# Attention output turned by TensorE instead of VectorE, with a new order of steps

## The chip, the cores and the metric

The kernel runs on one core of one Trainium2 chip. The time is device microseconds of one launch. Before the change three runs took 1088.64, 1089.55 and 1085.87 us, the median is 1088.64 us. The profiled execution is the one of 1088.64 us; its span in the trace is 1086.8 us, so 1.8 us lie around it.

The engines: TensorE (PE) multiplies and, with an identity matrix as one operand, turns a tile around (a transpose); it writes only to PSUM. VectorE (DVE) and ScalarE (ACT) read PSUM and SBUF. GpSimd (POOL) does small elementwise work here, and SyncE (SP) issues all DMAs.

## The reference, cut to what matters

Sixteen batch items go through two layers one after the other: self attention and cross attention with 16 heads of 16, an MLP with 1024 hidden features, and then a second layer of single-head attentions.

```python
def attention(x, ctx, wq, wk, wv, wo):      # x: (B, 256, 256)
    q = (x @ wq).reshape(B, S, NH, HD)      # NH = HD = 16
    k = (ctx @ wk).reshape(B, Skv, NH, HD)  # Skv: 256 (self), 77 (cross)
    v = (ctx @ wv).reshape(B, Skv, NH, HD)
    scores = einsum('bqhd,bkhd->bhqk', q, k) * HD ** -0.5
    attn = softmax(scores)
    out = einsum('bhqk,bkhd->bqhd', attn, v).reshape(B, S, NH * HD)
    return out @ wo

h = x + attention(rmsnorm(x), rmsnorm(x), ...)      # "sa"
h = h + attention(rmsnorm(h), context, ...)         # "ca"
h = h + (silu(hn @ wg) * (hn @ wu)) @ wd            # "mlp", hn = rmsnorm(h)
# second layer: LayerNorms, attention of h on the context, 256 -> 4 -> 256 with GELU,
# attention of the result on itself, gammas and residuals
```

All is float32. A product of two float32 matrices is made from three products of rounded parts (hi·hi, lo·hi, hi·lo), so each transposed activation is kept as a `hi` tile, written by ACT as a copy, and a `lo` tile, written by DVE as the difference.

## The kernel before, in words

One item is cut into named steps, such as `qk.sa`, `S.sa.3` or `gu.5`, and a step has a part on several engines. For each engine the table `ORDER` (lines 48 to 74) writes one row of steps; the engine's program runs this row again and again. The number behind the `@` says by how many items the step is ahead of or behind the row's index, so a row holds steps of up to ten items at once: a software pipeline written by hand. Nothing is reordered on the chip: each engine does its row in order, and a step that waits holds up all behind it. `run` (line 382) unrolls the rows at the start and at the end, and loops in between.

The steps that matter here, for `sa` and `ca` each:

- `S` (PE L993) makes the scores for the maxima, into a two-buffer PSUM `ring`; DVE reduces them (L770 for sa, L775 for ca). `maxT` (PE L1000, ACT L621) turns the negated maxima, and SP sends them by DMA into a row of the packed operands.
- `E` (PE L1013) makes the scores again, less the maximum, into the same ring, and ACT takes the exponential (L631).
- `pv` (PE L1027) multiplies the probabilities with the values, into the single PSUM buffer `od`. Each group of 32 partitions holds one head: 16 outputs and the row sum in the 16 others.
- `o` (DVE L786): a `transpose` of `od` in blocks of 32x32, from [partition, 512] to `oS`. `oT` (DVE L791, L794, L797): the reciprocal of the sums, the division into `at`, and a second block transpose back to `atS`, a view of `oS`.
- `aT` (ACT L638, DVE L801): the `hi` and `lo` parts of the result, in `atT`.
- `wo` (PE L932) is the product with the output weights, and DVE adds the residual (L813).

A PSUM tile of `ring` is used by PE steps in turn: their position in PE's row, modulo two, says which of the two buffers a step gets. `reuse` (line 343) makes a step wait until the step before it on the same buffer has been read. There are 35 users of the ring in a row, an odd number, so the last of one row and the first of the next share a buffer. A second ring, `mring`, serves the MLP (`gu`, PE L932, DVE L819 and L821), the second layer and the MLP's transposes. `dnp` (PE L1058) accumulates the down product in `down_ps`.

Other names of the prediction: `T` are transposes of normalised activations (PE L940, ACT L587, DVE L748), `xn` the normalisation (DVE L743), `cT` the transpose of the context (PE L947, ACT L595, DVE L753), `s2` the score product of the last attention (PE L1122), `pv2` its second product (PE L1134), `nCT` a transpose of the second layer (PE L1068, ACT L672), `qk` and `v` the projections (PE L932). GELU (ACT L685) and the exponential (ACT L631) need different tables of ACT, so there is a table load for each in every item. The weights come in at the start: `wl` is SP's load, `ws` the split in ACT and DVE; they do nothing for later items.

## Time and profile before

| | |
|---|---|
| runs | 1085.87, 1088.64, 1089.55 us |
| profiled execution | 1088.64 us, span 1086.8 us |
| busy over the span | PE 947.9, DVE 744.7, ACT 592.1, POOL 253.9 us |
| one item in the steady part (305 to 717 us, seven times) | 58.80 us |
| busy in such a stretch, mean | PE 56.18, DVE 45.46, ACT 35.94, POOL 15.28 us |
| TensorE clock granted | mean 0.946 of full speed; 1.00 in the steady part |
| DMA | 62.50 MB on the queue that SP issues to, 17.6% of the 16 engines' span |

The chain of work that ended last is by engine PE 68%, DVE 16%, issue 7%, ACT 6%. Matmuls are pipelined: the length that the trace gives a matmul is from its start to its end in the array, and the next can start before; what a matmul costs PE is the distance between starts.

### The profile page before, as it was taken

The page shows a single profiled execution, that of the slowest core. Times are in us where ns is not written, and L with a number is a line of the kernel's source. Part 1 is how long each engine was busy: PE and PEld are TensorE (multiplying, and loading weights), DVE is VectorE, ACT ScalarE, POOL GpSimd, SP SyncE. Part 2 cuts the span into 40 slices and gives each one's busy share as a digit, 9 for nine tenths or more (in the row PEclk, how much of TensorE's full clock was granted, in tenths as well). Part 3 has the DMA queues.
Part 4 walks back from the last instruction along what each step waited for, and adds up shares of the span by engine and source line. Part 5 has one row for each costly group of instructions (what it writes and reads, how often), then busy time and mean ns, then how long its engine had stood idle before and what let it go on. Part 6 is the DMA issues. An engine that isn't in the chain of part 4 may idle for free.

```text
span 1086.8 us, 21930 instructions
## 1 busy us (share of the span) xinstructions
PE 947.9 (87%) x8172; PEld 778.3 (72%) x8172; DVE 744.7 (69%) x1607; ACT 592.1 (54%) x1254; POOL 253.9 (23%) x306
## 2 busy tenths in 40 slices
PE   2457889899989999999999998999999999998854
PEld 1435577777878777878787787877787878787752
DVE  3534565768777777778796877777777878665542
ACT  4142436474757565665657475756566564745332
POOL 4000011112223131313131222313131313231332
PEclk9776779999999999999999999999999999999786
DMA  5311203020212121121212011212212111010000
GB/s 168 106 51 57 92 27 97 31 74 24 63 69 65 69 64 69 54 78 54 78 37 73 31 58 69 66 69 65 70 56 79 55 70 42 25 36 17 13 11 10
DMA packets 68866, 63.61 MB, mean 59 GB/s; under 512 B 17156, under 2 KB 64173, under 8 KB 68784
## 3 DMA queue, kind: packets, MB, share of 16 engines
q1 hardware_dynamic: 68784, 62.50, 17.6%
q8 instruction: 53, 0.87, 0.3%
q14 instruction: 29, 0.24, 0.1%
HBM read 16.18 MB, written 4.19 MB: 19 GB/s over the span
## 4 chain that ended last, share of the span: by engine, by line
PE 68%; DVE 16%; issue 7%; ACT 6%; DMA 1%; POOL 1%; SPq 1%; ACTq 0%; DVEq 0%; POOLq 0%
PE ring L932 16%; PE mring L932 16%; PE od L1027 9%; DVE mx_sa L770 7%; PE ring L1013 6%; PE down_ps L1058 5%; PE ring L993 4%; PE mring L1122 3%; ACT probs L631 2%; DVE xn_a L743 2%; PE ring L940 2%; PE mring L1068 2%; PE mring L1085 1%; DVE l_buf L890 1%; DVE oS L786 1%
## 5 line engine op out<-in xcount | busy, mean ns | idle before, releaser
L631 ACT ACTIVATE probs<-ring 128x1024 f32<-128x1024 f32 (+1 forms) x192 | 192.3, 1024 | 42.9 <-PE ring L1013 40.5
L770 DVE TENSOR_REDUCE mx_sa<-ring 128x4 f32<-128x1024 f32 x128 | 152.2, 1215 | 16.8 <-PE ring L993 16.8
L502 POOL TENSOR_TENSOR hidT_lo<-hid,hidT_hi 128x256 fp32r<-128x256 f32 x128 | 96.1, 751 | 244.7 <-ACT hidT_hi L654 244.7
L819 DVE SCALAR_TENSOR_TENSOR hid<-hid,mring 128x256 f32<-128x256 f32 x128 | 53.3, 417 | 77.5 <-ACT hid L646 77.5
L993 PE MATMUL ring<-pk_sa 63*128 63x256 f32 x512 | 67.2, 345 | 29.5 <-DVE mx_sa L770 15.0
L646 ACT ACTIVATE hid<-mring 128x256 f32<-128x256 f32 x128 | 48.9, 382 | 59.5 <-PE mring L932 54.4
L993 PEld LDWEIGHTS ring<-pk_sa 63*128 63x128 f32 x512 | 41.1, 199 | 56.1 <-issue 16.7
L1058 PE MATMUL down_ps<-down_hi,hidT_hi 128*128 128x256 f32 x256 | 78.1, 305 | 0.0
L786 DVE STREAM_TRANSPOSE oS<-od 128x512 f32<-128x512 f32 x64 | 45.9, 717 | 44.5 <-PE od L1027 44.1
L1058 PE MATMUL down_ps<-down_lo,hidT_hi 128*128 128x256 f32 x256 | 72.2, 282 | 0.0
L1058 PE MATMUL down_ps<-down_hi,hidT_lo 128*128 128x256 f32 x256 | 71.8, 281 | 0.0
L1027 PE MATMUL od<-probs,vz_sa 128*32 128x256 f32 x1024 | 71.6, 399 | 0.1
L661 ACT ACTIVATE l_buf<-mring 128x512 f32<-128x512 f32 (+1 forms) x48 | 25.2, 525 | 75.9 <-PE mring L1068 59.5
L775 DVE TENSOR_REDUCE mx_ca<-ring 128x4 f32<-128x308 f32 x128 | 53.8, 474 | 18.1 <-PE ring L993 18.1
L932 PE MATMUL mring<-hT_m_hi,gate_hi 128*128 128x256 f32 x256 | 62.9, 328 | 2.9 <-DVE hT_m_lo L748 2.2
L1013 PE MATMUL ring<-pk_sa 64*128 64x256 f32 x512 | 58.3, 328 | 7.3 <-ACT probs L631 3.4
L654 ACT ACTIVATE hidT_hi<-hid 128x256 fp32r<-128x256 f32 x128 | 53.2, 416 | 14.0 <-DVE hid L821 7.4
L821 DVE SCALAR_TENSOR_TENSOR hid<-hid,mring 128x256 f32<-128x256 f32 x128 | 53.8, 421 | 4.4
L1013 PEld LDWEIGHTS ring<-pk_sa 64*128 64x128 f32 x512 | 38.1, 195 | 25.8 <-ACT probs L631 7.5
L498 POOL TENSOR_TENSOR mlp_rstd<-mlp_meansq,half_neg 128x2 f32<-128x2 f32 x16 | 11.0, 689 | 191.1 <-DVE mlp_meansq L737 191.1
L1058 PEld LDWEIGHTS down_ps<-down_hi,hidT_hi 128*128 128x128 f32 x256 | 48.3, 189 | 5.7 <-issue 3.1
L932 PE MATMUL mring<-hT_m_lo,gate_hi 128*128 128x256 f32 x256 | 52.1, 286 | 0.0
(234 smaller groups left out, 2555.4 us busy)
## 6 DMA issues: line engine op xcount, KB each, us to landing
pk_sa<-qkT SPq DMA_DIRECT2D x96, 256.0 KB, 2.7
qpk_ca<-qkT SPq DMA_DIRECT2D x48, 256.0 KB, 2.7
x_sb<-x SPq DMA_DIRECT2D x16, 256.0 KB, 2.7
...
```

Of the source, the lines that this page charges most:

```text
L502: nc.gpsimd.tensor_tensor(hidT[1][:, m % HID, :], hid[:, m % 2, :], hidT[0][:, m % HID, :].bitcast(F32), ALU.subtract).then_inc(S["hidlo"] ...
L631: nc.scalar.activation(granule(g, tag)[0:rows_, i0:i0 + 2, :, :].rearrange("p i h t -> p h i t"), ring_tile(("E", tag, k))[0:rows_].rearra ...
L770: nc.vector.tensor_reduce(mx[tag][:, :, :, k].rearrange("p q h -> p h q"), ps[:].rearrange("p h (q t) -> p h q t", t=T), AX_X, ALU.max).th ...
L775: nc.vector.tensor_reduce(mx[tag][:, :, half, 2 * C * (k % 2) + k // 2:2 * C * (k % 2) + k // 2 + C + 1:C].rearrange("p q i -> p i q"), v, ...
L786: nc.vector.transpose(oS[:, c].rearrange("p h t -> p (h t)"), od[:].rearrange("p h t -> p (h t)")).then_inc(S[tag, "o"].sem, 1)
L819: nc.vector.scalar_tensor_tensor(out=hid[:, m % 2, :], in0=hid[:, m % 2, :], scalar=1.0, in1=ps[:, 0:T], op0=ALU.add, op1=ALU.mult).then_i ...
L821: nc.vector.scalar_tensor_tensor(out=hid[:, m % 2, :], in0=hid[:, m % 2, :], scalar=0.5, in1=ps[:, T:2 * T], op0=ALU.mult, op1=ALU.mult).t ...
L932: last = mm(outs, left(a, k % chunks), right(b, k % chunks), start=(k == 0), stop=(k == total - 1))
L993: last = mm(ps[:, half, col:col + kw], qpk[tag][r, slot, q * P:(q + 1) * P], kpk[tag][r, slot, :], start=True, stop=True)
L1013: last = mm(ps[0:rows_, half, u * T:(u + 1) * T], kpk[tag][r, slot, kt * P:kt * P + rows_], qpk[tag][r, slot, :], start=True, stop=True)
L1027: last = mm(od[32 * i:32 * i + 32, half, :], vz[tag][0:rows_, kt, 8 * c + 2 * i + half, :], granule(g, tag)[0:rows_, i, half, :], start=(k ...
L1058: last = mm(down_ps[:, q, :], hidT[a][:, m % HID, q * P:(q + 1) * P], wt["down"][b][:, m, :], start=(m == 0 and q == 0 and k == 0), stop=( ...
```

## The change

The attention output is turned by PE, not by DVE. ACT copies `od` to `oS` as it is (`o`, now in ACT's row). PE turns `oS` with eight 128x128 transposes against the identity into a tile of `ring` (`oT`). DVE takes the reciprocal of the sums and divides, reading this PSUM tile, and writes `at` with the queries on the partitions. PE turns `at` back with four transposes into another tile of `ring` (`aT`), and ACT and DVE make `hi` and `lo` from it. The three block transposes of DVE for each attention (two L786, one L797) are gone. `oS` is now free once `oT` has been made, and `at` once `aT` has. The rows of `sa_wo` and `ca_wo` are permuted on the host before the launch, to the order in which the heads now come.

The ring has 39 users in a row (35 before). One wait of `v.ca` on `cTlo` is left out. The `ORDER` of all five engines is a new one. In the diff the first `out_heads` is ACT's, the second (removed) is DVE's, the third is PE's.

```diff
-        dnp.3@-2 dnp.4@-2 cT.ca@0 nCT@-3 gu.7@-2 E.ca.1@-1 E.ca.2@-1 s2@-3 E.ca.3@-1 pv.ca.0@-1 S.sa.0@1 pv.ca.1@-1 v.ca@0 wo.sa@0 dnp.5@-2 dnp.6@-2 S.sa.1@1
...
+        qk.sa@1 pv.sa.2@0 pv.sa.3@0 E.ca.0@-1 E.ca.1@-1 gu.7@-2 oT.sa@0 E.ca.2@-1 pv.ca.0@-1 nCT@-3 cT.ca@0 aT.sa@0 dnp.4@-2 E.ca.3@-1 dnp.5@-2 wo.sa@0
...
-    "ring": (2, users("pe", lambda s: s[0] in ("qk", "v", "wo", "cT", "maxT", "S", "E") or s[0] == "T" and s[1] != "mlp")),
+    "ring": (2, users("pe", lambda s: s[0] in ("qk", "v", "wo", "cT", "maxT", "S", "E", "oT", "aT") or s[0] == "T" and s[1] != "mlp")),
...
-    "oS": (1, users("dve", lambda s: s[0] == "o" and s[2] == 0)),
+    "oS": (1, users("act", lambda s: s[0] == "o" and s[2] == 0)),
...
-                "oS": lambda: [(S[tag, "atlo"], 1)],
-                "at": lambda: [(S[tag, "at"], 1)],
+                "oS": lambda: [(S[tag, "oT"], 1)],
+                "at": lambda: [(S[tag, "aT"], 1)],
...
+            def out_heads(n, tag, c):
+                act.wait_ge(S[tag, "pv"].sem, S[tag, "pv"].at(n, (QT if tag == "sa" else 1) * (c + 1)))
+                if c == 0:
+                    reuse(act, "oS", ("o", tag, 0), n)
+                nc.scalar.activation(oS[:, c], od[:], ACT.Copy).then_inc(S[tag, "o"].sem, 1)
+
             def attended(n, tag):
-                act.wait_ge(S[tag, "at"].sem, S[tag, "at"].at(n, 1))
+                act.wait_ge(S[tag, "aT"].sem, S[tag, "aT"].at(n, 1))
                 reuse(act, "atT", ("aT", tag), n)
-                nc.scalar.activation(atT[0][:], atS, ACT.Copy).then_inc(S[tag, "athi"].sem, 1)
+                nc.scalar.activation(atT[0][:].rearrange("p c t -> p (c t)"), ring_tile(("aT", tag))[:, 0, :], ACT.Copy).then_inc(S[tag, "athi"].sem, 1)
...
-            def out_heads(n, tag, c):
-                nc.vector.transpose(oS[:, c].rearrange("p h t -> p (h t)"), od[:].rearrange("p h t -> p (h t)")).then_inc(S[tag, "o"].sem, 1)
-
             def normalise(n, tag):
-                heads = oS[:].rearrange("p c h (b e) -> p (c h) b e", e=32)
-                dve.wait_ge(S[tag, "o"].sem, S[tag, "o"].at(n, 2))
+                dve.wait_ge(S[tag, "oT"].sem, S[tag, "oT"].at(n, 1))
+                heads = ring_tile(("oT", tag)).rearrange("p q (h e) -> p (q h) e", e=32)
...
-                nc.vector.transpose(atS.rearrange("p c (b t) -> p b c t", b=QB), at[:]).then_inc(S[tag, "at"].sem, 1)
...
             def v(n, tag):
-                if tag == "ca":
-                    pe.wait_ge(S["cTlo"].sem, S["cTlo"].at(n, 1))
...
+            def out_heads(n, tag):
+                pe.wait_ge(S[tag, "o"].sem, S[tag, "o"].at(n, 2))
+                ps = fill(n, "oT", tag)
+                for c in range(C):
+                    for half in range(2):
+                        for q in range(QT):
+                            k = 2 * c + half
+                            last = nc.tensor.transpose(ps[:, q, k * P:(k + 1) * P], oS[:, c, half, q * P:(q + 1) * P], ident[:])
+                last.then_inc(S[tag, "oT"].sem, 1)
+
+            def attended(n, tag):
+                pe.wait_ge(S[tag, "at"].sem, S[tag, "at"].at(n, 1))
+                ps = fill(n, "aT", tag)
+                for c in range(C):
+                    for q in range(QT):
+                        last = nc.tensor.transpose(ps[:, 0, c * T + q * P:c * T + (q + 1) * P], at[:, q, c * P:(c + 1) * P], ident[:])
+                last.then_inc(S[tag, "aT"].sem, 1)
```

**The cross attention's second half, on PE.** `pk_sa` into `ring` are score products S.sa, `od` is `pv.ca`, `ca_wv` is `v.ca`. Before:

```order
L1013 MATMUL ring<-qpk_ca,kpk_ca 77x256 x4
L348 ISA
L1027 MATMUL od<-probs,vz_ca 32x256 x8
L983 ISA
L348 REGISTER_ALU
L993 MATMUL ring<-pk_sa 128x256 x4
L1020 REGISTER_ALU
L348 ISA
L1027 MATMUL od<-probs,vz_ca 32x256 x8
L932 MATMUL ring<-ca_wv_hi,cT_hi 77x256 x2
L932 MATMUL ring<-ca_wv_lo,cT_hi 77x256 x2
L932 MATMUL ring<-ca_wv_hi,cT_lo 77x256 x2
```

With the change, the new transposes of `sa` stand among the cross attention's E steps:

```order
L1036 MATMUL ring<-ident,oS 128x128 x8
L348 REGISTER_ALU
L1010 MATMUL ring<-qpk_ca,kpk_ca 77x256 x4
L1024 MATMUL od<-probs,vz_ca 32x256 x8
L1130 ISA
L348 ISA
L1084 MATMUL mring<-ident,l_buf 128x128 x4
L943 ISA
L946 MATMUL ring<-ident,ctx_sb 128x77 x2
L348 REGISTER_ALU
L1044 MATMUL ring<-ident,at 128x128 x4
```

`pv.ca.0` is now followed by `nCT`, `cT`, the new `aT.sa` and more, and no longer by one score step and then `pv.ca.1`.

**The end of the row, on ACT.** `qkT` is `qk.sa`, `oS` the new copy `o.sa.1`, `probs` the first exponential of the cross attention. With the change (before, the copy from `od` was not there and the table load followed `qkT`):

```order
L604 ACTIVATE qkT<-ring 128x2x256
L605 ACTIVATE qkT<-ring 128x2x256
L639 ACTIVATE oS<-od 128x512
L631 ACT_TABLE_LOAD
L631 ACTIVATE probs<-ring 77x2x2x256
```

The copy, which waits for `pv.sa.3`, now stands ahead of the table load.

**The score maxima, on DVE.** `hT_m_lo` is the MLP's `T`, `xn_a` the cross attention's normalisation. Before:

```order
L770 TENSOR_REDUCE mx_sa<-ring 128x2x2
L743 TENSOR_SCALAR xn_m<-h,mlp_rstd 128x256 x2
L890 SCALAR_TENSOR_TENSOR l_buf<-mring,srec,bc 128x256 x2
L737 TENSOR_SCALAR ca_meansq<-ca_sumsq 128x2
L770 TENSOR_REDUCE mx_sa<-ring 128x2x2
L748 TENSOR_TENSOR hT_m_lo<-mring,hT_m_hi 128x512
L743 TENSOR_SCALAR xn_a<-h_ca,ca_rstd 128x256 x2
L770 TENSOR_REDUCE mx_sa<-ring 128x2x2 x2
```

With the change:

```order
L776 TENSOR_REDUCE mx_sa<-ring 128x2x2
L749 TENSOR_SCALAR xn_m<-h,mlp_rstd 128x256 x2
L743 TENSOR_SCALAR ca_meansq<-ca_sumsq 128x2
L889 SCALAR_TENSOR_TENSOR l_buf<-mring,srec,bc 128x256 x2
L776 TENSOR_REDUCE mx_sa<-ring 128x2x2
L749 TENSOR_SCALAR xn_a<-h_ca,ca_rstd 128x256 x2
L754 TENSOR_TENSOR hT_m_lo<-mring,hT_m_hi 128x512
L776 TENSOR_REDUCE mx_sa<-ring 128x2x2 x2
```

`xn_a` has moved ahead of `hT_m_lo`; PE's `gu.0` needs `hT_m_lo`.

## Rows read from the trace of the kernel before

**Rows 1.** The page: busy time, PE and its clock in 40 slices, chain of waits

```profile
PE 947.9 (87%) x8172; PEld 778.3 (72%) x8172; DVE 744.7 (69%) x1607; ACT 592.1 (54%) x1254; POOL 253.9 (23%) x306
...
PE   2457889899989999999999998999999999998854
...
PEclk9776779999999999999999999999999999999786
...
PE 68%; DVE 16%; issue 7%; ACT 6%; DMA 1%; POOL 1%; SPq 1%; ACTq 0%; DVEq 0%; POOLq 0%
```

**Rows 2.** Windows: length, busy us of each engine (instructions), clock, DMA

```profile
423.15:481.95 58.80, 56.25 (x512) 46.44 (x510) 45.53 (x100) 35.94 (x77) 15.30 (x18) 1.00 0.19 61
...
sum 411.60, PE 393.23 PEld 325.37 DVE 318.24 ACT 251.60 POOL 106.92; mean PE 56.18 PEld 46.48 DVE 45.46 ACT 35.94 POOL 15.28
```

**Rows 3.** Waits of PE from 305 to 835 us: total, times, longest

```profile
PE ring L947 <- ACT probs L631: 7.9, 9, 1.0
PE ring L940 <- DVE mx_sa L770: 6.1, 9, 0.7
PE ring L993 <- DVE mx_sa L770: 4.6, 9, 0.6
PE od L1027 <- DVE oS L786: 4.1, 9, 0.5
```

**Rows 4.** Timeline of PE: start, length, line, operation, count [idle before <- whom]

```profile
501.75 0.66 PE L940 MATMUL ring<-ident,xn_a 128*128 128x128 f32 x4 [0.63 <-DVE mx_sa L770]
...
508.69 0.66 PE L1068 MATMUL mring<-ident,l_buf 128*128 128x128 f32 x4
509.10 0.36 PE L1058 MATMUL down_ps<-down_hi,hidT_hi 128*128 128x256 f32 x1
...
524.26 1.07 PE L1027 MATMUL od<-probs,vz_sa 128*32 128x256 f32 x16
525.26 0.66 PE L940 MATMUL ring<-ident,xn_a 128*128 128x128 f32 x4
525.67 0.48 PE L932 MATMUL mring<-hT_m_hi,gate_hi 128*128 128x256 f32 x2
525.99 0.40 PE L932 MATMUL mring<-hT_m_lo,gate_hi 128*128 128x256 f32 x2
526.23 0.39 PE L932 MATMUL mring<-hT_m_hi,gate_lo 128*128 128x256 f32 x2
```

**Rows 5.** Line L940, 480 to 550 us: duration in ns min/median/max

```profile
L940 PE MATMUL ring<-ident,xn_a x8: 272/273/328, 501.7 to 525.6; 128*128 128x128 f32 x8
```

**Rows 6.** Lines by form: count | busy, mean ns | idle before, releaser

```profile
L786 DVE STREAM_TRANSPOSE oS<-od 128x512 f32<-128x512 f32 x64 | 45.9, 717 | 44.5 <-PE od L1027 44.1
...
L797 DVE STREAM_TRANSPOSE oS<-at 128x512 f32<-128x512 f32 x32 | 22.8, 711 | 1.1
...
L661 ACT ACTIVATE l_buf<-mring 128x512 f32<-128x512 f32 x32 | 19.1, 598 | 64.3 <-PE mring L1068 59.5 <-PE mring L1110 4.8
```

**Rows 7.** Timeline of ACT around the exponential's table load

```profile
533.23 1.28 ACT L631 ACT_TABLE_LOAD   x1
534.53 1.02 ACT L631 ACTIVATE probs<-ring 77x1024 f32<-77x1024 f32 x1
```

**Rows 8.** Timeline of DVE across the score maxima

```profile
491.50 0.69 DVE L813 TENSOR_TENSOR h<-h_ca,ring 128x512 f32<-128x512 f32 x1 [0.45 <-PE ring L932]
...
498.07 0.68 DVE L748 TENSOR_TENSOR hT_m_lo<-mring,hT_m_hi 128x512 fp32r<-128x512 f32 x1
498.67 1.88 DVE L743 TENSOR_SCALAR xn_a<-h_ca,ca_rstd 128x256 f32<-128x256 f32 x2
500.47 2.34 DVE L770 TENSOR_REDUCE mx_sa<-ring 128x4 f32<-128x1024 f32 x2
```

**Rows 9.** The start: timeline of SP's queue

```profile
29.29 0.37 SPq L421 DMA_DIRECT2D probs<-w_down  x1
...
37.44 4.10 SPq L455 DMA_DIRECT2D pk_sa<-qkT  x6
```

More of the change, by code:

```diff
@@ L67 @@
+        lnstat.nx@-1 ws.10@1 scn@-2 S.ca.0@0 ws.8@2 gu.4@-1 S.ca.1@0 gu.5@-1 S.ca.2@0 S.ca.3@0 maxsplit.ca@0 glo@-2 ws.4@4
     """,
     "pe": """
[L69 to L71 removed]
@@ L72 @@
-        E.sa.7@1 S.ca.1@0 pv.sa.2@1 pT@-2 S.ca.2@0 S.ca.3@0 h4@-2 pv.sa.3@1 T.sa@2 gu.6@-1 maxT.ca@0 dnp.1@-1 f2@-2 qk.sa@2 dnp.2@-1 E.ca.0@0
+        qk.sa@1 pv.sa.2@0 pv.sa.3@0 E.ca.0@-1 E.ca.1@-1 gu.7@-2 oT.sa@0 E.ca.2@-1 pv.ca.0@-1 nCT@-3 cT.ca@0 aT.sa@0 dnp.4@-2 E.ca.3@-1 dnp.5@-2 wo.sa@0
+        S.sa.0@1 pv.ca.1@-1 v.ca@0 oT.ca@-1 s2@-3 aT.ca@-1 S.sa.1@1 dnp.6@-2 dnp.7@-2 wo.ca@-1 S.sa.2@1 p2T@-3 S.sa.3@1 nXT@-2 S.sa.4@1 pv2@-3 S.sa.5@1 v.sa@1
+        T.mlp@-1 S.sa.6@1 S.sa.7@1 gu.0@-1 T.ca@0 gu.1@-1 maxT.sa@1 qk.ca@0 gu.2@-1 E.sa.0@1 E.sa.1@1 gu.3@-1 nFT@-2 dnp.0@-1 E.sa.2@1 E.sa.3@1 pv.sa.0@1
@@ L73 @@
+        sc@-2 E.sa.4@1 E.sa.5@1 pv.sa.1@1 gu.4@-1 E.sa.6@1 S.ca.0@0 gu.5@-1 S.ca.1@0 E.sa.7@1 dnp.1@-1 pT@-2 S.ca.2@0 S.ca.3@0 h4@-2 gu.6@-1 T.sa@2 dnp.2@-1
+        maxT.ca@0 dnp.3@-1 f2@-2
     """,
@@ L314, in freed @@
                                   "E": lambda: (S[tag, "exp"], k + 1), "wo": lambda: (S[tag, "res"], 1),
-                                  "cT": lambda: (S["cTlo"], 1), "maxT": lambda: (S[tag, "mT"], 1)}[name]()],
+                                  "cT": lambda: (S["cTlo"], 1), "maxT": lambda: (S[tag, "mT"], 1),
+                                  "oT": lambda: (S[tag, "at"], 1), "aT": lambda: (S[tag, "atlo"], 1)}[name]()],
                 "od": lambda: [(S[tag, "o"], k // (QT if tag == "sa" else 1) + 1)],
@@ L699, in _ @@
             flat = lambda t: t[:].rearrange("p c t -> p (c t)")
-            run(act, "act", {"ws": split_w, "h1": h1_for_ca, "norm": norm, "T": transposed, "cT": ctx_transposed, "qk": qk, "v": v, "maxT": maxT, "E": exps, "aT": attended, "gu": gu, "hi": hid_hi,
+            run(act, "act", {"ws": split_w, "h1": h1_for_ca, "norm": norm, "T": transposed, "cT": ctx_transposed, "qk": qk, "v": v, "maxT": maxT, "E": exps, "o": out_heads, "aT": attended, "gu": gu, "hi": hid_hi,
                       "nFT": affine("nFT", "nf", nFT, T, "scmm"),
@@ L1161 @@
         arrays[f"w_{n}"] = np.ascontiguousarray(L0(n).reshape(D, C, PAIRS, 2, HD).transpose(0, 1, 3, 4, 2).reshape(D, NH * HD))
+    for n in ("sa_wo", "ca_wo"):
+        arrays[f"w_{n}"] = np.ascontiguousarray(L0(n).reshape(2, NH // 4, 2, HD, D).transpose(0, 2, 1, 3, 4).reshape(NH * HD, D))
     nc = bacc.Bacc("TRN2", target_bir_lowering=False, num_devices=1)
```

46 lines of the change are left out of this document (19 added, 27 removed).

## The prediction, on record before the run

> **What bounds the kernel now.** I began with the page. PE is busy 947.9 of 1086.8 us, and the slices show 8s and 9s from the fifth on, with the clock at full speed in the middle; the chain of waits is 68% PE and 16% DVE [rows 1]. So PE is the bound, and DVE is the bound in places. Next I cut the steady part into stretches of one item each. All seven are 58.80 us long, PE is busy 56.18 us of it on average, DVE 45.46, ACT 35.94, at a granted clock of 1.00, the higher level of 2.4 GHz [rows 2]. 16 x 58.80 is 941 us; the other 146 us of the span are the filling and draining of the pipeline.
>
> PE stands still 58.80 - 56.18 = 2.62 us in an item. The waits name four places, nine times each in 530 us [rows 3]: `cT` (L947) waits 7.9 / 9 = 0.88 us for an exponential, because the ring has an odd number of users and `cT`, first of the row, has the buffer of `E.ca.0`; `T.ca` (L940) 0.68 us and a score step (L993) 0.51 us for DVE's maxima; `pv.ca.1` (L1027) 0.46 us for DVE's transpose of `od`, which has one buffer. Together 2.53 of the 2.62 us. Taking work off DVE can win back only from these, whereas each microsecond given to PE is on the path.
>
> **The change, part by part, for one item.** The sum is made against the profiled execution, 1088.64 us with a span of 1086.8 us; it is also the median of the three runs.
>
> *PE, added.* What a 128x128 transpose costs is read from starts: four of them begin at 508.69, and the next group at 509.10, so 0.41 us for four, 0.1025 us each [rows 4]. The new steps have 8 + 4 = 12 for each attention, 24 in an item: 2.46 us. The operands are of the same size and type, so I take no range for this, apart from changes of kind: behind transposes the first pair of a product takes 0.32 us (525.67 to 525.99) where the next takes 0.24 us (525.99 to 526.23), 0.08 us more [rows 4]. Going through PE's two rows and marking where the kind of matmul changes (transpose, plain float32, rounded product, score in half the rows, pv in column groups), I count 49 changes before and 55 after, but those from transposes to rounded products fall from seven to six and those at score steps stay at 32. I take 0.1 us; the ends are 0 and 6 x 0.08 = 0.48 us.
>
> A rule speaks against reading it so. The Trainium skill, TensorE: Matmul & The Clock Gate, Part 4: PE-mode transpose, has a 128x128 transpose at about 275 ns inside a kernel. The trace agrees on the length of one, 273 ns in the median [rows 5], and differs on the cost, as the starts are 0.1025 us apart. By the page's figure laid end to end the sum would get 6.6 us an item in place of 2.46 us, an estimate from that page.
>
> *DVE, removed.* Four L786 at 0.717 us and two L797 at 0.711 us [rows 6]: 4.29 us, so DVE goes from 45.5 to about 41.2 us in an item. The division and reciprocal stay, now reading PSUM; other DVE operations of that size that read PSUM take the same 0.68 us (L748 at 498.07 [rows 8]). DVE is not the bound over an item, so this is worth only what it takes from PE's waits.
>
> *ACT, added.* Four copies of 128x512 from PSUM at 0.598 us (L661 is the same form [rows 6]): 2.4 us, to 38.3 of some 61. It is covered by PE's work except where PE waits for ACT in turn (first place below). The `hi` copy reads PSUM instead of SBUF, same size: nothing either way. The permuted weights load the same bytes, nothing. The dropped wait of `v.ca`: `cTlo` comes long before, since `aT.sa`, `dnp` and `wo.sa` stand between; nothing.
>
> *The waits of PE, place by place.* I walked the new rows with the lengths from the timelines.
>
> - Head of the row. 39 users is odd again, but the shared buffer is now that of `maxT.ca` and `qk.sa`; `dnp.3` and `f2` (about 1.3 us) lie between and the copy of the maxima is 0.37 us, so the 0.88 us of `cT` goes. What is late next: `oT.sa` gets the buffer of `E.ca.0`, whose exponential comes behind the copy `o.sa.1` and a table load. Taking the end of `qk.sa` as zero, the two `pv.sa` of 1.00 us each (524.26 to 525.26) and a change of kind end at 2.1 us [rows 4]; with some 0.3 us for the handover to ACT, my estimate, the copy runs from 2.4 to 3.0, the load of 1.28 to 4.3, the exponential of 1.02 to 5.3 [rows 6, 7]. PE has `E.ca.0` and `E.ca.1`, some 0.4 us each, and `gu.7`, twelve products in six pairs or 0.32 + 5 x 0.24 = 1.5 us [rows 4], behind `pv.sa.3`, and is at `oT.sa` at 4.4. It waits 0.9 to 1.0 us. I take 1.0. Queued behind it are `E.ca.2` and `pv.ca.0`, so it is paid in full.
> - `pv.ca.1`: between it and `pv.ca.0` there are now some 5 us of other steps against a copy of 0.6 us, so its 0.46 us goes. But `oT.ca` follows `pv.ca.1` with only `v.ca` (0.8 us) between, and the copy of `od` starts about 0.3 us behind `pv.ca.1` and takes 0.6: it waits 0.1 to 0.4 us, I take 0.3. `aT.ca` is covered by the 1.9 us of `s2` against 1.1 us of DVE.
> - The maxima. From `wo.ca`'s residual (491.50) to the end of the sixth maximum, which frees `T.ca` at 501.75 [rows 4, 8], DVE has the same instructions before and after, none of them removed; it is busy all the way, so the 10.25 us stay. This is why the lighter DVE does not help here. Moreover `xn_a` (1.88 us for two, starting at 498.67) has moved ahead of `hT_m_lo`, which was done at 498.75 [rows 8]. Now it is done about 1.2 us before the freeing of `T.ca` (one maximum, half of the 2.34 us), and `gu.0` of 1.5 us has to fit in between: 0.35 us later. So 0.68 + 0.51 become about 1.5 us, with ends 0.6 (if less comes before it and DVE gets ahead) and 2.4 (if it comes with gaps, such as `S.sa.7` waiting for `v.sa`, whose copy now stands behind that of the MLP's `T`).
>
> Sum of waits: 1.0 + 0.3 + 1.5 and 0.2 that I cannot place: 3.0 us against 2.6. An item then takes 56.18 + 2.46 + 0.1 + 3.0 = 61.7 us, 2.9 to 3.0 more. Ends: with half of the old waits gone 56.18 + 2.46 + 1.3 = 59.9, with all upper ends 56.18 + 2.94 + 4.2 = 63.3.
>
> *The ends of the run.* In the first four slices, 109 us, PE is busy about half the time, the clock at 0.6 to 0.9 [rows 1], so most of the added transposes lie in idle time. The chain from `pv` to `wo` loses two DVE transposes in a row (one of `od`, L797: 1.43 us) and gets a copy of 0.6 and two PE steps of 0.82 and 0.41: 0.4 us longer, a few times. The load of `w_down`, issued at 29.29, will stand behind the first half of the packing DMAs, which begin at 37.44 [rows 9], and ahead of the second half: a megabyte in front of them, 0 to 3 us; the fifth score step, which needs them, came only 9 us later. I count the 16 items as 14 full ones at 3.0 us (42) and 3 us for both ends: 45 us. That gives 1088.6 + 45 = 1134 us.
>
> **The rivals.**
>
> 1. *The waits go away.* For it: three of the four are waits for DVE, DVE gets 4.3 us lighter, and `cT` and `pv.ca.1` have more in front of them in the new row. Against: the maxima's stretch keeps all its DVE work, and a new ring step stands behind the table load. All 2.62 us gone makes 56.18 + 2.56 = 58.7, the same as now: 1087 to 1092 us.
> 2. *Faster: the ends are bound by DVE and latencies.* For it: 16% of the chain is DVE, PE is half idle in the first slices [rows 1], and DVE's maxima have to wait there behind its own transposes. It decides only if rival 1 holds as well, since otherwise the steady part costs at least 15 us. Its price is six or seven transposes of 0.72 us off the filling and as many off the draining: 9 us, 1080 us.
> 3. *ACT becomes late.* ACT would have to turn over copies for PE's new transposes among exponentials of 1.02 us; where such a copy gets behind one exponential more at both `oT` steps, the item gets 2 x 1.02 us more: 61.7 + 2.0 = 63.7, 14 x 4.9 + 3 = 72, so 1160 us. For it: the copy of `od` stands right next to table load and exponentials. Against: ACT is idle 39% of the time [rows 2].
> 4. *Transposes at full length.* 24 x 0.273 = 6.6 us an item, 4.1 us more than in my sum: 1134 + 58 = 1192 us. The Trainium skill's page above is the rule for it. Against: rows 4.
>
> **How the numbers follow.** My forecast has 0.76, between 59.9 and 63.3 us for an item: 1107 to 1155 us. Rival 1 has 0.07, of which 0.05 within 0.3%, the rest just above it. Rival 2 has 0.05, rival 3 0.11, rival 4 0.01. A difference of 0.3%, about 3 us, is what a measurement of this kernel can tell from none. Faster is thus 0.05, the same 0.05, slower 0.90. For the range I take 1106 to 1155: it leaves out rivals 1, 2 and 4 and the upper half of rival 3.
>
> **What would show it right or wrong.** In the steady part an item of 61 to 62.5 us with PE busy near 58.7 and DVE near 41; starts 0.1025 us apart in L1036 and L1044; no wait of `pv.ca.1` or `cT`; a wait of L1036 for the exponential L631 of about 1 us; waits of L939, L990 or of `gu.0` (L931) for DVE of 1 us and more. The forecast is wrong if PE's idle time in an item falls under 1.5 us, if the transposes cost more than 3 us an item, or if the filling and draining, 146 us now, change by more than 6 us.

## The result: 1130 us, 3.8% slower

| | before | after |
|---|---|---|
| median of four runs | 1089.1 us (1085.87 to 1089.66) | 1130.16 us (1126.09 to 1133.89) |
| ratio | | 1.0383, 95% interval 1.0333 to 1.0433 |
| profiled execution, span | 1088.64, 1086.8 us | 1125.0, 1123.2 us |
| item in the steady part | 58.80 us | 61.17 us |
| PE busy, PE idle in it | 56.18, 2.62 us | 58.99, 2.18 us |
| DVE, ACT busy in it | 45.46, 35.94 us | 41.18, 38.24 us |

The forecast was 1134 us, in a range of 1106 to 1155. The profiled execution of after is faster than its four other runs, whose mean granted clock goes from 0.944 (1133.16, 1133.89) to 0.951 (1127.16). Every number of the trace of after below belongs to the 1125.0, so the traces explain 36.4 us of difference in span, not the 41 of the medians.

From the page of after, busy times, PE and its clock in 40 slices, and the chain's shares, to be held against [rows 1] (PEld is PE's loading of weights):

```profile
PE 987.9 (88%) x8556; PEld 820.1 (73%) x8556; DVE 677.3 (60%) x1511; ACT 627.3 (56%) x1318; POOL 247.9 (22%) x306
...
PE   2467889899999999999999999999999999988854
...
PEclk9676789899999999999999999999999999999986
...
PE 74%; DVE 11%; ACT 7%; issue 6%; DMA 1%; POOL 1%; SPq 0%; ACTq 0%; DVEq 0%; POOLq 0%
```

PE has 384 matmuls more (24 an item) and 40.0 us more work; DVE has lost 67.4 us of work, and the span has grown all the same. DVE's share of the chain fell from 16% to 11%, PE's rose from 68% to 74%. The windows of the steady part of after (length, busy of PE, PEld, DVE, ACT, POOL with instructions, clock) answer to [rows 2]. It is cut into seven stretches of 61.17 us:

```profile
435.15:496.32 61.17, 59.10 (x535) 49.32 (x536) 41.20 (x93) 38.23 (x82) 14.75 (x18) 1.00 0.18 58
...
sum 428.19, PE 412.91 PEld 345.58 DVE 288.27 ACT 267.66 POOL 103.18; mean PE 58.99 PEld 49.37 DVE 41.18 ACT 38.24 POOL 14.74
```

The 2.37 us more of an item are 2.81 us more of PE's work less 0.44 us of its idle time. Where the idle time is, the waits of PE in after from 305 to 835 us say (total, times, longest), against [rows 3]:

```profile
PE ring L1036 <- ACT probs L631: 7.0, 9, 0.9
PE ring L990 <- ACT vz_sa L614: 6.6, 9, 0.7
PE mring L1084 <- DVE hid L820: 3.8, 8, 0.5
PE ring L990 <- DVE mx_sa L776: 2.1, 9, 0.3
```

All four waits of before are gone or small: no `cT`, no `pv.ca.1` for `od`, no `T.ca`, and the score steps wait 0.23 us for maxima instead of 0.51. In their place stand `oT.sa` for an exponential (0.78 us an item), `S.sa.7` for the copy of `v.sa` (0.73), and `nFT`, an `mring` step, for DVE's MLP product (3.8 us in eight, 0.47 each). Of before's 2.53 us named there, 0.23 is of the same kind; 1.98 is new.

The timeline of PE in after (start, length, line, operation, count, idle before) shows the new work. `oT` is L1036, `aT` is L1044:

```profile
496.23 1.09 PE L1036 MATMUL ring<-ident,oS 128*128 128x128 f32 x8 [0.70 <-ACT probs L631]
497.25 0.46 PE L1010 MATMUL ring<-qpk_ca,kpk_ca 64*77 64x256 f32 x4
...
499.28 0.60 PE L1044 MATMUL ring<-ident,at 128*128 128x128 f32 x4
499.63 0.37 PE L1074 MATMUL down_ps<-down_hi,hidT_hi 128*128 128x256 f32 x1
...
505.57 1.09 PE L1036 MATMUL ring<-ident,oS 128*128 128x128 f32 x8
506.49 1.89 PE L1138 MATMUL mring<-l_buf 128*128 128x256 f32 x8
...
508.22 0.60 PE L1044 MATMUL ring<-ident,at 128*128 128x128 f32 x4
508.75 0.51 PE L990 MATMUL ring<-pk_sa 63*128 63x256 f32 x4
...
519.08 0.50 PE L990 MATMUL ring<-pk_sa 63*128 63x256 f32 x4
520.32 0.51 PE L990 MATMUL ring<-pk_sa 63*128 63x256 f32 x4 [0.74 <-ACT vz_sa L614]
```

From start to start the four groups take 1.02, 0.35, 0.92 and 0.53 us, 2.82 together: 0.088 to 0.133 us for each transpose, the change of kind behind it included. This is PE's 2.81 us. One transpose is 272/273/329 ns long (minimum, median, maximum), as those of [rows 5] were.

To see the pipeline's ends apart from its middle, take the start of ACT's copy `h_ca<-h`, which comes once in each item. Before, the first is at 87.56 us and the last at 959.74; after, at 88.08 and 999.46. The eleven middle intervals (from the fourth mark to the fifteenth) took 646.7 us and take 672.8, 2.37 us more each and 26.0 in all. The first three intervals went from 171.2 to 181.9 us (+10.7), the last from 54.2 to 56.7 (+2.5), the time ahead of the first mark by +0.5, and the tail behind the last from 127.1 to 123.7 us (-3.3). Sum: 36.4 us. The clock has a part in both ends. In the first three intervals it is granted at its lower level of 1.2 GHz for 41 us before and 48 us after, in the tail for 45 us before and 29 us after. In the tail PE is busy for 84.0 us instead of 90.2 and idle for 39.8 instead of 36.9, so the tail got shorter by the clock and not by less waiting. In the middle both run at 1.00.

### The profile page after: what moved, and what is told of

Read it like the earlier page. It is cut to its first block, busy times and chain, and to the rows that moved or that the text cites. A ratio compares the mean times of both kernels' runs of the same rounds, so it can differ in the third digit from the quotient of the medians.

```text
span 1123.2 us, 22700 instructions
## 1 busy us (share of the span) xinstructions
PE 987.9 (88%) x8556; PEld 820.1 (73%) x8556; DVE 677.3 (60%) x1511; ACT 627.3 (56%) x1318; POOL 247.9 (22%) x306
## 4 chain that ended last, share of the span: by engine, by line
PE 74%; DVE 11%; ACT 7%; issue 6%; DMA 1%; POOL 1%; SPq 0%; ACTq 0%; DVEq 0%; POOLq 0%
PE ring L931 17%; PE mring L931 12%; PE od L1024 9%; PE down_ps L1074 8%; PE ring L990 6%; PE ring L1010 4%; DVE mx_sa L776 3%; PE ring L1036 3%; PE mring L1138 3%; PE mring L1150 3%; DVE l_buf L853 3%; ACT probs L631 2%; PE mring L1084 2%; PE mring L1101 1%; PE ring L939 1%
## 5 line engine op out<-in xcount | busy, mean ns | idle before, releaser
L502 POOL TENSOR_TENSOR hidT_lo<-hid,hidT_hi 128x256 fp32r<-128x256 f32 x128 | 92.8, 731 | 451.7 <-ACT hidT_hi L660 451.7
L1074 PE MATMUL down_ps<-down_hi,hidT_hi 128*128 128x256 f32 x256 | 81.9, 320 | 0.0
L931 PE MATMUL mring<-hT_m_hi,gate_hi 128*128 128x256 f32 x256 | 65.4, 337 | 3.7 <-DVE hT_m_lo L754 2.8
L1024 PE MATMUL od<-probs,vz_sa 128*32 128x256 f32 x1024 | 68.1, 397 | 0.0
L1010 PE MATMUL ring<-pk_sa 64*128 64x256 f32 x512 | 56.6, 329 | 7.1 <-ACT probs L631 3.5
L639 ACT ACTIVATE oS<-od 128x512 f32<-128x512 f32 x64 | 38.1, 595 | 42.6 <-PE od L1024 42.6
L604 ACT ACTIVATE qkT<-ring 128x512 fp32r<-128x512 f32 x32 | 19.1, 598 | 74.7 <-PE ring L931 74.7
L767 DVE TENSOR_TENSOR qkT<-ring,qkT 128x512 fp32r<-128x512 f32 x32 | 22.1, 692 | 56.9 <-ACT qkT L604 56.9
L931 PEld LDWEIGHTS mring<-hT_m_hi,gate_hi 128*128 128x128 f32 x256 | 39.8, 190 | 19.5 <-issue 8.6
L660 ACT ACTIVATE hidT_hi<-hid 128x256 fp32r<-128x256 f32 x128 | 50.6, 410 | 5.6 <-DVE hid L820 3.7
L1084 PE MATMUL mring<-ident,l_buf 128*128 128x128 f32 x192 | 32.0, 291 | 23.2 <-DVE l_buf L853 12.6
```

What stands on the lines that cost most here:

```text
L502: nc.gpsimd.tensor_tensor(hidT[1][:, m % HID, :], hid[:, m % 2, :], hidT[0][:, m % HID, :].bitcast(F32), ALU.subtract).then_inc(S["hidlo"] ...
L931: last = mm(outs, left(a, k % chunks), right(b, k % chunks), start=(k == 0), stop=(k == total - 1))
L1010: last = mm(ps[0:rows_, half, u * T:(u + 1) * T], kpk[tag][r, slot, kt * P:kt * P + rows_], qpk[tag][r, slot, :], start=True, stop=True)
L1024: last = mm(od[32 * i:32 * i + 32, half, :], vz[tag][0:rows_, kt, 8 * c + 2 * i + half, :], granule(g, tag)[0:rows_, i, half, :], start=(k ...
L1074: last = mm(down_ps[:, q, :], hidT[a][:, m % HID, q * P:(q + 1) * P], wt["down"][b][:, m, :], start=(m == 0 and q == 0 and k == 0), stop=( ...
L1084: last = nc.tensor.transpose(ps[:, at0:at0 + rows_], src[:, q, c * P:(c + 1) * P], ident[0:rows_, 0:rows_])
```

## The experiments

The theory at this point: the loss is PE's own time for 24 transposes, whatever DVE is relieved of and whatever the order. The rivals: the new order makes the loss, through the new waits; or copies of ACT do. Each time below is a median, with its ratio to the kernel before on the same chip (95% interval), and the item is between marks of the same kind, in the steady part.

**The transposes alone, in the kernel before** (`t_in_before`). Each `wo` step, two in an item, gets twelve transposes of the identity into a half of its tile that is not used; everything else, DVE's own transposes too, stays.

```diff
                 ps = fill(n, "wo", tag)
+                for k in range(12):
+                    nc.tensor.transpose(ps[:, 1, (k % 4) * P:(k % 4 + 1) * P], ident[:], ident[:])
```

> The kernel before, its order of steps untouched, with twelve more 128x128 transposes of the identity in each wo step, into the half of that step's ring tile that nothing reads: 24 more PE transposes in an item and nothing else. If what the change costs is PE's own time, an item grows from 58.80 us by 24 x 0.1025 = 2.5 us, a little more with a change of kind at each step: 14 to 16 items make +36 to +42 us, 1125 to 1132 us. If PE's idle 2.6 us in an item can take them up (rival), it stays under 1105 us. If each costs its full 0.273 us, an item grows by 6.6 us and the time is near 1190 us.

Measured: 1129.68 us (1128.98 to 1131.54), ratio 1.0391 [1.0373, 1.0409]; an item takes 61.40 us, 2.60 more than before. Its waits of PE, same view as above:

```profile
PE ring L947 <- ACT probs L631: 7.9, 9, 1.0
PE ring L940 <- DVE mx_sa L770: 6.2, 9, 0.7
PE ring L993 <- DVE mx_sa L770: 4.6, 9, 0.6
PE od L1027 <- DVE oS L786: 4.1, 9, 0.5
```

They are those of [rows 3] to within 0.1 us, so the transposes push everything back by their length (2.60 / 24 = 0.108 us each) and hide under no wait. This kernel, with DVE as loaded as before, is as slow as the changed one (1130.16). The DVE time taken away and the new order together buy 0.2 us an item (61.40 against 61.17) and nothing that the medians show.

**Fewer transposes in the changed kernel** (`t_fewer_after`). It leaves out 16 of the 24 transposes: only two of eight are made in each `oT`, and two of four in each `aT`.

```diff
-                            last = nc.tensor.transpose(ps[:, q, k * P:(k + 1) * P], oS[:, c, half, q * P:(q + 1) * P], ident[:])
+                            if k == 3:
+                                last = nc.tensor.transpose(ps[:, q, k * P:(k + 1) * P], oS[:, c, half, q * P:(q + 1) * P], ident[:])
...
+                        if c == 1:
```

> The changed kernel with two of the eight transposes of od's copy and two of the four of the second turn left, so 8 in place of 24 in an item; the rest of the result is stale, the work of the other engines, the waits and the order stay. If PE's time is the cost, an item gets 16 x 0.1025 = 1.6 us shorter, 61.17 to about 59.5, and the time goes from 1130 to 1103 to 1108 us. If the cost lies in the waits and hand-overs of the new chain (rival), PE would only stand still longer and the time stays above 1120 us.

Measured: 1109.8 us (1107.26 to 1119.22), ratio 1.0231 [1.0182, 1.0281], above the 1103 to 1108 that I expected; an item takes 59.94 us, 1.2 less than after. PE's busy time fell by 1.7 us, 0.10 us for each of the 16. The rest came back as a wait that after hasn't got: `E.ca.2` (L1010) for an exponential, 3.9 us in nine items, 0.43 each, beside the four of after. The removed transposes were part of what covered that exponential. So the price of PE's time is confirmed, and at this head of the row ACT's chain stands close behind PE.

**Is the copy behind the wait of `oT.sa`?** (`copy_behind_exp`). ACT's copy of `od` goes behind the exponential of `E.ca.0`, whose buffer `oT.sa` waits for.

```diff
-        ... qk.sa@2 o.sa.1@1 E.ca.0@0 ws.0@6
+        ... qk.sa@2 E.ca.0@0 o.sa.1@1 ws.0@6
```

> The changed kernel with two steps of ACT's row exchanged: E.ca.0, with its table load, ahead of the copy o.sa.1. My theory says oT.sa waits 0.78 us in an item because its ring buffer is freed by the exponential of E.ca.0, which stands behind that copy and the table load. Then the exponential ends about 1.3 us earlier, the copy ends at about the time PE reaches oT.sa, and the wait falls to 0 to 0.3 us: 0.5 to 0.8 us an item, 1117 to 1122 us. Rival: ACT's sum of work up to E.ca.1 is the same, so the wait only moves to oT.sa's wait for the copy or to E.ca.2: no change, 1127 to 1133 us.

Measured: 1119.7 us (1117.11 to 1120.47), ratio 1.0285 [1.0266, 1.0304]. Where the rows are unrolled an item takes 60.1 to 60.3 us and `oT.sa` waits no more; in the hardware loop (some four items in the middle) it takes 61.5. Two stretches of ACT's timeline in this kernel, the first from unrolled rows, the second from the loop:

```profile
371.01 1.28 ACT L631 ACT_TABLE_LOAD   x1
372.31 1.02 ACT L631 ACTIVATE probs<-ring 77x1024 f32<-77x1024 f32 x1
373.23 0.58 ACT L639 ACTIVATE oS<-od 128x512 f32<-128x512 f32 x1
...
555.69 1.28 ACT L631 ACT_TABLE_LOAD   x1 [1.10 <-PE ring L1010]
556.99 1.02 ACT L631 ACTIVATE probs<-ring 77x1024 f32<-77x1024 f32 x1
557.91 0.58 ACT L639 ACTIVATE oS<-od 128x512 f32<-128x512 f32 x1
```

and PE in the same loop row:

```profile
558.63 1.09 PE L1036 MATMUL ring<-ident,oS 128*128 128x128 f32 x8 [1.07 <-ACT oS L639]
```

Unrolled, ACT loads its table while the scores are still being made. In the loop the load stands 1.10 us idle until PE's scores of `E.ca.0` have come, and only then runs for 1.28 us; `oT.sa` pays 1.07 us for it. The wait of `oT.sa` is what the prediction said, ACT's chain of copy, load and exponential. An unrolled item gets 1.0 us shorter when it goes, 0.84 of it PE's idle time.

**The transpose of the MLP ahead of `v.sa`** (`t_mlp_first`). `S.sa.7` needs the buffer of `v.sa`. ACT copies the MLP's `T` first and `v.sa` behind it, while PE makes them the other way round, so ACT could not start on `v.sa` until `T.mlp` was there. The two are exchanged on PE.

```diff
-        ... S.sa.5@1 v.sa@1
-        T.mlp@-1 S.sa.6@1 ...
+        ... S.sa.5@1 T.mlp@-1 v.sa@1
+        S.sa.6@1 ...
```

> The changed kernel with one exchange in PE's row: T.mlp ahead of v.sa. Theory: S.sa.7 waits 0.74 us in an item for ACT's copy of v.sa, which stands in ACT's row behind the MLP's hi copy, and that one cannot start before PE's T.mlp, which PE now makes behind v.sa. With T.mlp first, the copy of v.sa starts about 0.3 us behind v.sa's end: the wait falls from 0.74 to about 0.3 us and nothing takes its place, 0.4 us an item, 1121 to 1126 us. Rival: the stretch is held by DVE's maxima and the wait only changes its name: 1127 to 1133 us.

Measured: 1121.62 us (1120.87 to 1121.91), ratio 1.03 [1.0283, 1.0317]. The wait for `vz_sa` falls from 6.6 to 2.3 us in nine items, the one for `hid` is 4.3, the others stay; an item takes 60.6 to 60.8 us. PE arrives 0.5 us sooner at `T.ca` and still doesn't wait there for the maxima: DVE has that much room in after.

**The order alone** (`order_alone`). The data flow of before, with DVE's block transposes and no `oT`, `aT` or `oS` copy, but all five rows of after. The four `o` steps of each row on DVE had to be given places: `o.sa.0` ahead of `S.ca.0`, `o.sa.1` behind `gu.6`, `o.ca.0` behind `aT.sa` and `o.ca.1` behind `S.sa.0`.

```diff
+        ... gu.6@-2 o.sa.1@0 lncen.nc@-3 ... cT.ca@0 aT.sa@0 o.ca.0@-1 gu.7@-2 ...
+        ... S.sa.0@1 o.ca.1@-1 oT.ca@-1 ... o.sa.0@1 scn@-2 S.ca.0@0 ...
```

> The data flow of the kernel before (VectorE's block transposes, no new PE work, ring of 35 users) with the row order of the changed kernel for all five engines; the four o steps stand in VectorE's row where their buffer is needed. If the new order itself costs nothing, PE's 56.2 us and 2 to 3 us of waits make 58 to 59.5 us an item, 1080 to 1100 us. If the order of the changed kernel is what costs (rival), an item takes over 60.5 us and the time is 1115 us or more. The o steps were put in by hand, so a loss up to 1 us an item by their place can't be told from one by the order.

Measured: 1092.9 us (1083.78 to 1095.11, ten runs), ratio 1.0032 [1.0008, 1.0057]. A window of one item in its loop, and of one unrolled item:

```profile
435.39:494.62 59.23, 56.54 (x512) 46.80 (x510) 44.86 (x100) 36.03 (x79) 15.69 (x18) 1.00 0.19 60
670.58:728.33 57.75, 56.15 (x514) 46.80 (x510) 44.74 (x100) 36.10 (x79) 15.60 (x18) 1.00 0.19 63
```

PE's busy time is that of before to within 0.4 us, so the order changes the idle time: 1.6 us unrolled, 2.7 in the loop, where before has 2.6 everywhere. Unrolled, the new order is 1.0 us an item better and the transposing on PE costs 61.17 - 57.75 = 3.4 us on top, 2.8 of it work of PE and 0.6 waits. In the loop the order's gain is lost again; marks there are 59.2 us apart. In the medians nothing of it is left: this kernel is 0.3% slower than before. Its PE timeline shows why (the two waits come four times, in the loop's rows only), and ACT's ahead of them:

```profile
478.01 0.46 PE L1014 MATMUL ring<-qpk_ca,kpk_ca 64*77 64x256 f32 x4 [0.51 <-ACT probs L632]
479.00 1.07 PE L1028 MATMUL od<-probs,vz_ca 77*32 77x256 f32 x16 [0.52 <-ACT probs L632]
```

```profile
475.64 1.28 ACT L632 ACT_TABLE_LOAD   x1 [1.10 <-PE ring L1014]
476.94 2.84 ACT L632 ACTIVATE probs<-ring 77x1024 f32<-77x1024 f32 x3
```

The table load again. Beside this the tail behind the last mark is 133.0 us against 127.1 of before, with a clock of 0.86 from 940 to 1000 us (0.97 in before). The run `order_t_first` below, the same order with one exchange, has a tail of 127.0 us with a clock of 0.96 in those 60 us. PE is idle for 40.1 us of either tail, and busy for 92.8 us here and 86.9 there, so the 6 us are PE's own work at a lower clock. Why the clock fell here is open.

**Three repairs of the changed kernel** (`after_three_edits`). The two edits above, and an exponential of one element ahead of `E.ca.0`'s wait, which brings the table load forward.

```diff
             def exps(n, tag, k):
+                if (tag, k) == ("ca", 0):
+                    nc.scalar.activation(warm[:], normw[0:1, 0, 0:1], ACT.Exp)
```

> The changed kernel with the exchange of E.ca.0 and the copy o.sa.1 on ACT, the exchange of T.mlp and v.sa on PE, and an exponential of one element ahead of E.ca.0's wait. In the run with the first exchange alone the trace shows the table load at once in the unrolled rows and only behind a wait for PE in the loop's rows (1.10 us of idle before it), where oT.sa then waits 1.07 us. The small exponential pulls the load ahead of that wait. If that reading holds, no row has a wait of oT.sa above 0.3 us, an item takes 60.0 us or less in all rows, and the time is 1106 to 1113 us. If the wait in the loop has another cause, it stays 1.0 us in the loop and the time is 1113 to 1118 us. In any case it stays above the kernel before, since PE alone is busy 59 us.

Measured: 1113.75 us (1112.35 to 1115.96), ratio 1.0237 [1.0216, 1.0257], just above the 1106 to 1113 that I expected and at the foot of the range for another cause. The trace decides for the table load: `oT.sa` waits no more in any row, and what is left is `hid` 4.3, `vz_sa` 2.3 and maxima 2.1 us in nine items. An item takes 59.7 us unrolled (60.2 in the loop) with PE busy for 58.7 of it: even with no wait at all the changed kernel would only be where before stands, at 58.80.

**Less waiting in the kernel before**, twice. `before_less_wait` moves `cT.ca` behind `gu.7` on PE, ACT and DVE, and `v.ca` ahead of `pv.ca.1`; `before_less_wait_2` puts `cT.ca` behind `E.ca.1` on PE and ACT instead, with the rest as in the first.

```diff
-        dnp.4@-2 cT.ca@0 nCT@-3 gu.7@-2 E.ca.1@-1 E.ca.2@-1 ... pv.ca.1@-1 v.ca@0
+        dnp.4@-2 nCT@-3 gu.7@-2 cT.ca@0 E.ca.1@-1 E.ca.2@-1 ... v.ca@0 pv.ca.1@-1
```

```diff
+        dnp.4@-2 nCT@-3 gu.7@-2 E.ca.1@-1 cT.ca@0 E.ca.2@-1 ... v.ca@0 pv.ca.1@-1
```

> The kernel before with its waits moved under work: cT.ca behind nCT and gu.7 on PE (and likewise on ACT and DVE), and v.ca ahead of pv.ca.1. Theory: PE's waits are the only thing besides its work that sets the time, so taking away 0.88 us (cT) and 0.46 us (pv.ca.1) of an item of 58.80 us gives 57.5 us, 1066 to 1072 us, faster than the kernel before. Rival: a wait moved is taken up by the next one on the ring (E.ca.1, wo.sa): 1080 to 1089 us.

> The kernel before with its waits moved under work, second form. The first form (1105.4 us) failed by a wait of its own: cT.ca had been put behind gu.7 on all engines, so its lo part came late, and E.ca.2, on the same ring buffer, waited 1.65 us for it in each item. Here cT.ca stands between E.ca.1 and E.ca.2 on PE and behind the exponential of E.ca.1 on ACT, so it takes the other buffer and its lo part is needed only by E.ca.3, behind s2 (1.9 us); v.ca stays ahead of pv.ca.1. If PE's waits are what can be won, the waits of cT (0.88 us) and pv.ca.1 (0.46 us) go: 57.5 us an item, 1066 to 1075 us. Rival: E.ca.1 inherits the wait for the exponential of E.ca.0 in part: 1075 to 1086 us.

Measured: 1105.38 us, ratio 1.0159 [1.0138, 1.0179], and 1095.06 us, ratio 1.0053 [1.0031, 1.0075]. Both missed a gain that I had expected or thought possible. The waits for `probs` by `cT` and for `od` are gone in both, and one wait of PE is new in each. The first from `before_less_wait`, from 305 to 835 us:

```profile
PE ring L1013 <- DVE cT_lo L753: 14.2, 9, 1.7
```

the second from the timeline of `before_less_wait_2`, where it comes to 10.8 us in nine items:

```profile
537.09 0.46 PE L1013 MATMUL ring<-qpk_ca,kpk_ca 64*77 64x256 f32 x4
537.49 0.35 PE L947 MATMUL ring<-ident,ctx_sb 77*128 77x77 f32 x2
539.12 0.46 PE L1013 MATMUL ring<-qpk_ca,kpk_ca 64*77 64x256 f32 x4 [1.28 <-ACT probs L631]
```

In the first, `E.ca.2` needs `cT`'s buffer, and DVE comes to `cT` only behind `qk.sa`, `aT.sa` and `gu.7`. In the second it needs the buffer of `E.ca.1`, whose exponential ACT starts at 538.05, behind other work. 0.88 + 0.46 us were removed, 1.6 and 1.2 us came. The next user of the ring waited for the same two engines. These waits are the ends of chains on ACT and DVE, and the chains were not made shorter.

The new waits alone do not make the first kernel 17 us slower. Where the clock stays at 1.00 its item takes 59.1 to 59.2 us, 0.3 more than before. In five of the eleven items between the fourth and the fifteenth mark it takes 60.7 to 60.8 us, because PE's own work gets longer there. Two items of `before_less_wait` from mark to mark, one of each kind:

```profile
441.09:501.93 60.84, 57.97 (x513) 47.41 (x511) 45.52 (x100) 35.79 (x79) 15.31 (x18) 0.97 0.18 59
562.68:621.88 59.20, 56.23 (x512) 46.48 (x510) 45.51 (x100) 35.80 (x80) 15.33 (x18) 1.00 0.19 61
```

and `s2` (L1122), the first behind the wait in an item of the slower kind, the second in one that kept its clock:

```profile
486.02 0.46 PE L1013 MATMUL ring<-qpk_ca,kpk_ca 64*77 64x256 f32 x4 [1.65 <-DVE cT_lo L753]
486.41 3.63 PE L1122 MATMUL mring<-l_buf 128*128 128x256 f32 x8
...
427.21 2.00 PE L1122 MATMUL mring<-l_buf 128*128 128x256 f32 x8
```

In all five the clock falls to its lower level, 1.2 GHz, between 0.4 and 1.2 us behind the end of this wait. The eleven items are 12.0 us longer than before's, and some 8 of it are these five. The other six have the same wait and kept 1.00; why, no run shows. The clock of `before_less_wait_2`, with waits of 1.2 us there, stayed at 1.00 in all eleven.

**The new order, repaired, with the old data flow** (`order_t_first`, then `order_three_edits`). First the exchange of `T.mlp` and `v.sa` in `order_alone`; then also `dnp.0` ahead of `nFT` and the one-element exponential.

```diff
-        gu.3@-1 nFT@-2 dnp.0@-1 E.sa.2@1
+        gu.3@-1 dnp.0@-1 nFT@-2 E.sa.2@1
```

> The data flow before in the order of the changed kernel, as in the run order_alone, with T.mlp ahead of v.sa on PE. order_alone showed 57.76 us an item in the middle but 1092.9 us in all, since it loses at the ends what it wins in the middle. The exchange takes 0.4 us off each item as in the changed kernel: 57.3 us and 1084 to 1090 us. If the end of the run and its clock decide, it stays at 1090 to 1095 us.

> order_t_first (1080.9 us), the data flow before in the order of the changed kernel, with two more edits: dnp.0 ahead of nFT on PE, since nFT waits 0.46 us for DVE's second product of gu.2 in every item and dnp.0 has 0.72 us of work that needs none of it; and the one-element exponential ahead of E.ca.0's wait, since in the four rows of the loop E.ca.2 and pv.ca.0 wait together 0.9 us for an exponential whose table load stands behind a wait. 0.46 us x 14 items and 4 x 0.9 us make 10 us: 1068 to 1074 us. If the table load is not the reason, 1072 to 1078 us.

Measured: 1080.88 us (1075.74 to 1083.85), ratio 0.9925 [0.9896, 0.9954], below the 1084 to 1090 that I expected, and 1072.14 us (1066.0 to 1077.4), ratio 0.9863 [0.981, 0.9916]. The trace of the second is that of its fastest execution, 1066.0. The waits of PE in `order_three_edits` from 305 to 835 us:

```profile
PE ring L997 <- DVE mx_sa L774: 2.6, 10, 0.3
PE ring L997 <- ACT vz_sa L616: 2.6, 10, 0.3
PE ring L936 <- issue: 0.9, 4, 0.2
```

The waits for exponentials and for `hid` are gone. An item takes 56.75 us unrolled, 57.3 in the loop. This kernel is 1.4% faster than before and 58 us faster than the changed one. Against `after_three_edits` (1113.75), which has the same order and two of the three repairs, it is 42 us faster, some 7 of them by the third repair (0.47 us an item), so the larger part lies in the data flow. The new order gains 17 us once it has repairs that the change did not have, and the transposing on PE costs about twice that.

## Why the prediction came out, step by step

- *The bound.* Right: PE sets the item, and what PE gets is paid in full. `t_in_before` shows this by itself.
- *PE's added time.* The sum had 2.56 us (0.1025 us for each transpose, 0.1 for changes of kind), the windows show 2.81. The 0.25 us more I put down to changes of kind; they are within the bounds given. Against 0.1025 us each, `aT.sa` is 0.06 us shorter, `oT.ca` 0.10, `aT.ca` 0.12 and `oT.sa` 0.20 us longer.
- *DVE and ACT.* 41.2 and 38.3 us forecast, 41.18 and 38.24 measured; the copy from `od` takes 595 ns for 598. DVE's time is right only in sum, see the next points.
- *`cT` and `pv.ca.1`.* Both waits gone, as said.
- *`oT.sa`.* The mechanism is as written, the table load and exponential behind the copy; 0.78 us against 1.0. The handover to ACT, estimated at 0.3 us, is 0.14: `pv.sa` ends and PE goes on at 493.11, the copy starts at 493.25. Counted from the end of `qk.sa` (491.24) the copy starts at 2.0 us and not at 2.4, and the exponential ends at 4.9 and not at 5.3. ACT's timeline of after, with the load at once behind the copy:

```profile
493.25 0.60 ACT L639 ACTIVATE oS<-od 128x512 f32<-128x512 f32 x1 [0.67 <-PE od L1024]
493.86 1.28 ACT L631 ACT_TABLE_LOAD   x1
495.16 1.93 ACT L631 ACTIVATE probs<-ring 77x1024 f32<-77x1024 f32 x2
```

- *`oT.ca`.* 0.3 us forecast, none came. The copy was done when `v.ca` was, since the handover is 0.14 us here too.
- *The stretch of the maxima: the step that failed.* The prediction had 1.5 us, because `xn_a` now stands ahead of `hT_m_lo` and would take the 1.88 us for two that it takes before, and because none of DVE's work there is removed. The work isn't removed but one part got shorter. The line of `xn_a` in before and in after (times, minimum/median/maximum in ns):

```profile
L743 DVE TENSOR_SCALAR xn_a<-h_ca,ca_rstd x18: 515/981/1447, 322.5 to 793.2; 128x256 f32<-128x256 f32 x18
```

```profile
L749 DVE TENSOR_SCALAR xn_a<-h_ca,ca_rstd x18: 341/344/348, 335.4 to 825.0; 128x256 f32<-128x256 f32 x18
```

  The same instruction on the same tile goes from 0.98 to 0.344 us. In before POOL's timeline has two large operations at that moment ([rows 8] have the two `xn_a` at 498.67, 1.88 us for both). At 148.06, in the filling, where POOL does nothing of the kind, the same two take 0.61:

```profile
148.06 0.61 DVE L743 TENSOR_SCALAR xn_a<-h_ca,ca_rstd 128x256 f32<-128x256 f32 x2
...
497.77 1.28 POOL L516 TENSOR_TENSOR o_sb<-l_buf,bc 128x512 f32<-128x512 f32 x1
499.13 1.28 POOL L518 TENSOR_TENSOR o_sb<-o_sb,bc 128x512 f32<-128x512 f32 x1
```

  In after this step (`bF`) stands elsewhere in POOL's row, and POOL is idle beside `xn_a`. So DVE got 1.27 us back in front of the freeing of `T.ca`, and neither `T.ca` nor `gu.0` waits. The stretch from `wo.ca`'s residual to the end of the sixth maximum, which was to stay at 10.25 us, went from 10.2 to 9.3. I read the length of a row and not what ran beside it. `order_alone`, which has after's order on POOL and before's data flow, has 342 ns too, so it is the order that does it and not the data flow. That POOL's operation is the cause was not tried by itself, but the trace of before separates the two cases without an exception: of its 32 `xn_a` of the cross attention, the 26 with such an operation beside them take 512 to 1447 ns and the six without 342 to 347; of its 32 `xn_m`, the same instruction on another tile, two are beside one, at 1341 and 1417 ns, and 30 are not, at 341 to 353.
- *`S.sa.7` for the copy of `v.sa`.* Named by the prediction only as a way to its upper end; it came, with 0.73 us. So of the maxima's 1.5 us, 0.23 + 0.73 = 0.96 are there, mostly by the mechanism that I had not put in the sum. With `vz_sa` cured, `T.ca` doesn't wait either, so the one did not hide the other.
- *Unplaced, 0.2 us.* It was `nFT` for `hid`, 0.47 us. Nothing in the prediction says why.
- *The waits in sum.* 3.0 forecast, 2.18 measured; item 61.7 forecast, 61.17 measured. The upper end of the waits, 4.2, is 0.2 more than the ends named one by one give (1.0 + 0.4 + 2.4 + 0.2).
- *The ends.* 16 times the growth of an item is 37.9 us, the span grew by 36.4; the prediction had 14 x 3.0 + 3 = 45. The filling hid next to nothing: its first three intervals grew by 7.5 us in `t_in_before`, where nothing but transposes is added, which is nearly their full length in three items (7.8), and PE's idle time in them is 21.6 us, for 21.8 before. The lower clock takes 41 us there in both kernels, so it has no part in this. The sentence that most of them lie in idle time there was wrong. In after they grew by 10.7 us, more than three steady items (7.1), with 7 us more at the lower clock, where PE's work takes longer. The tail got 3.3 us shorter. This is in the direction of rival 2, but by the clock, as PE's idle time in the tail grew; `t_in_before`, with DVE's transposes kept, has a tail of 128.0 us.

Of the signs that it named, the waits for DVE of 1 us and more did not come (0.23 us); the others did in the main, `oT.sa` short of its 1 us and the new transposes 0.088 to 0.133 us apart for 0.1025. By its own steps the sum comes 8.6 us too high for the execution that was profiled (1134 against 1125.0). The median of the four other runs stands 5 us above that execution, and this brings forecast and result together; it is not a merit of the sum.

The rivals: waits that go away (1087 to 1092 us) is out, since new ones came for 1.98 of them. Faster by ends is out: the filling grew, and the tail gave back 3.3 us. ACT late at both `oT` steps is out, since only one waits and by 0.78 us. Transposes at full length is out: 0.088 to 0.133 us each, not 0.273.

What stays open: why the executions of after lie between 1125 and 1134 us, and those of `order_alone` between 1084 and 1095. Their mean clocks differ (0.927 to 0.944 in `order_alone`), and in the steady part of the profiled ones the clock is 1.00. The ends are the likely place, but each kernel has one trace, and `before_less_wait` shows that the clock can fall in the steady part as well.
